# FFN stage: DMA transposes in place of TensorE transposes, x made two tiles ahead, the down product two tiles later

**Profiler page.** The page is one execution under the profiler, slowest core; times in us unless marked ns, Lnnn a source line. Parts: engine busy times, 40 slices in busy tenths (PEclk is TensorE's granted clock), DMA queues, the critical chain, the costliest instruction groups (busy, mean ns, idle before and its releaser), DMA issues. The chain is left out here.

```text
span 1431.5 us, 27068 instructions
## 1 busy us (share of the span) xinstructions
PE 1312.0 (92%) x9271; PEld 897.0 (63%) x9312; DVE 1060.4 (74%) x2008; ACT 699.0 (49%) x985; POOL 538.9 (38%) x686
## 2 busy tenths in 40 slices
PE   5999999996688999999999999988769999999998
PEld 4887878785666666677777777754424455555544
DVE  4566565765458888898888899887357777777775
ACT  3523233222316556655555555554336566666664
POOL 6343433301436677766666666663300000000000
PEclk9999999998769999999999999999889999999999
DMA  7656566433594555566666666651021111111110
GB/s 250 222 150 227 112 227 149 133 103 120 103 211 79 107 119 120 118 116 120 117 117 128 128 128 128 102 95 63 31 103 45 45 44 51 45 51 45 44 44 30
DMA packets 97705, 156.29 MB, mean 109 GB/s; under 512 B 13168, under 2 KB 47216, under 8 KB 96112
## 3 DMA queue, kind: packets, MB, share of 16 engines
q1 hardware_dynamic: 87664, 129.59, 37.7%
q0 software_dynamic: 7680, 25.17, 7.4%
q10 hardware_dynamic: 2304, 0.79, 0.5%
HBM read 107.53 MB, written 47.19 MB: 108 GB/s over the span
## 5 line engine op out<-in xcount | busy, mean ns | idle before, releaser
L733 ACT ACTIVATE stage<-a_ps 128x1536 f32<-128x1536 f32 x128 | 185.8, 1451 | 75.4 <-PE a_ps L898 75.3
L643 POOL TENSOR_SCALAR_AFFINE_SELECT stage<-stage 128x512 f32<-128x512 f32 x256 | 159.8, 647 | 59.2 <-ACT stage L733 55.8
L1005 DVE TENSOR_REDUCE a_mx<-a_ps 128x4 f32<-128x1024 f32 x128 | 156.2, 1220 | 4.9 <-PE a_ps L880 4.9
L1359 DVE SCALAR_TENSOR_TENSOR f_hh<-f_th,f_psA 128x512 f32<-128x512 f32 x128 | 87.7, 686 | 66.9 <-ACT f_th L1241 63.7
L1286 PE MATMUL f_psA<-wgq,f_xq 128*128 128x512 bf16 x503 | 130.5, 381 | 5.1 <-DVE f_hh L1359 2.5
L1286 PE MATMUL f_psA<-wuq,f_xq 128*128 128x512 bf16 x489 | 130.6, 383 | 1.2
L1241 ACT ACTIVATE f_th<-f_psA,f_sc 128x512 f32<-128x512 f32 x128 | 87.9, 687 | 75.9 <-PE f_psA L1286 70.7
L1298 PE MATMUL f_psD<-f_wdq,f_hq 128*128 128x512 bf16 x503 | 115.2, 379 | 1.2 <-ACT f_hq L1248 0.8
L253 PE MATMUL e_psY<-e_whi,e_xhi 128*128 128x512 f32 x384 | 107.3, 401 | 9.3 <-DVE e_xlo L366 9.3
L1002 DVE TENSOR_REDUCE a_mx<-a_ps 128x4 f32<-128x512 f32 x128 | 88.0, 687 | 37.0 <-PE a_ps L871 37.0
L285 ACT ACTIVATE e_sq<-e_y 128x512 f32<-128x512 f32 x32 | 20.2, 632 | 187.4 <-DVE e_y L371 187.4
(11 more groups left out here) (165 smaller groups left out, 2889.9 us busy)
## 6 DMA issues: line engine op xcount, KB each, us to landing
a_Q<-pq_scratch SPq DMA_DIRECT2D x192, 128.0 KB, 5.7
e_raw<-in_w_ffn SPq DMA_DIRECT2D x12, 1024.0 KB, 8.4
pq_scratch<-a_parts SPq DMA_DIRECT2D x32, 384.0 KB, 2.6
h_scratch<-e_h SPq DMA_DIRECT2D x32, 256.0 KB, 2.7
hb<-h_scratch SPq DMA_DIRECT2D x16, 512.0 KB, 6.2
stage<-h_scratch SPq DMA_DIRECT2D x16, 512.0 KB, 7.7
h_scratch<-stage SPq DMA_DIRECT2D x16, 512.0 KB, 7.1
f_hb<-h_scratch SPq DMA_DIRECT2D x32, 256.0 KB, 2.6
```

Of the source, the lines that this page charges most:

```text
L643: pool.affine_select(out=v, in_=v, compare_op=ALU.is_ge, fill=0.0, base=0, pattern=[[0, REP], [1, P]], channel_multiplier=-1).then_inc(cau ...
L733: act.activation(PR[:, g % 3, :], bank(TB, 3), ACT.Exp, scale=HD ** -0.5).then_inc(exp_set, 1)
L1005: dve.reduce_max(mx[:, 1, REP * g:REP * (g + 1)], bank(SB + 1, 2).rearrange("p (h k) -> p h k", h=REP), axis=AX.X)\
L1359: dve.scalar_tensor_tensor(hh[:, u % 2, n * D:(n + 1) * D], th[:, n % 2, :], 1.0, psA[:, UB + n % 2, :], ALU.add, ALU.mult).then_inc(hh_se ...
```

**Starting point.**

- median of 3 runs: 1431.79 us (1431.59 to 1433.75)
- the profiled execution's own time: 1433.46 us
- its span in the profile: 1431.5 us
- FFN stage, first product to end of span: 1050.7 to 1431.5 us
- TensorE busy, all stages: 1312.0 us (92%)
- VectorE busy: 1060.4 us (74%)
- ScalarE busy: 699.0 us (49%)

**Reference program.**

```python
def _quant_weight(w):
    scale = jnp.mean(jnp.abs(w)) + EPS
    return jnp.clip(jnp.round(w / scale), -1.0, 1.0) * scale

def _quant_act(x):
    scale = jnp.maximum(jnp.max(jnp.abs(x), axis=-1, keepdims=True), EPS) / 127.0
    return jnp.clip(jnp.round(x / scale), -128.0, 127.0) * scale

def bitlinear(x, w):
    return jnp.einsum('bsi,oi->bso', _quant_act(x), _quant_weight(w))

gate = jax.nn.sigmoid(bitlinear(x, w_gate))    # 512 -> 2048
up = bitlinear(x, w_up)                        # 512 -> 2048
out = bitlinear(gate * up, w_down)             # 2048 -> 512
# h = h + out, with x = _layernorm(h)
```

**Change tried.** The TensorE transposes, their identity and their PSUM tensors go. ScalarE now takes the 1536 off in SBUF (fp16 to bf16), x in one piece and h in two halves, and SyncE issues a DMA transpose of each piece from SBUF to SBUF. x is prepared two tiles ahead, and the down product of tile t stands in the middle of tile t + 2, between the second and third gate and up groups. VectorE's order within a tile changes, ScalarE's scaling of h is split in two and stands in the next tile, the residual is loaded a second time into a buffer of its own, and the down weights are loaded on ScalarE's queue. The semaphore increments on `held` stand between two waits and nothing waits for them.

```diff
...
-        idh = sb("f_idh", [P, P], F16)
         wdq = sb("f_wdq", [P, KF, D], BF16)
         stat = sb("f_stat", [P, 2, NT], F32)
         hsw = sb("f_hsw", [P, 3], F32)
         hb = sb("f_hb", [P, U, D], F32)
+        rb = sb("f_rb", [P, U, D], F32)
         xn = sb("f_xn", [P, D], F32)
         x16 = sb("f_x16", [P, 2, D], F16)
-        xq = sb("f_xq", [P, 2, KD, P], BF16)
+        xb = sb("f_xb", [P, 2, D], BF16)
+        xq = sb("f_xq", [P, U, KD, P], BF16)
         th = sb("f_th", [P, 2, D], F32)
         hh = sb("f_hh", [P, 2, FF], F32)
         mh = sb("f_mh", [P, NFF], F32)
-        h16 = sb("f_h16", [P, FF], F16)
-        hq = sb("f_hq", [P, KF, P], BF16)
+        h16 = sb("f_h16", [P, 2, HF], F16)
+        hs = sb("f_hs", [P, 2, HF], BF16)
+        hq = sb("f_hq", [P, 2, KF, P], BF16)
         sc = sb("f_sc", [P, U, 10], F32)
         psA = ctx.enter_context(nc.psum_tensor("f_psA", [P, 4, 512], F32))
-        psH = ctx.enter_context(nc.psum_tensor("f_psH", [P, 2, 1024], F16))
-        psX = ctx.enter_context(nc.psum_tensor("f_psX", [P, 1024], F16))
         psD = ctx.enter_context(nc.psum_tensor("f_psD", [P, 512], F32))
...
         def schedule(eng, it, start):
             start()
             for t in range(U):
-                it(t, t, 0, True, True, t > 0)
+                it(t, t, 0)
             with eng.Fori(1, NI - 1) as r:
                 for u in range(U):
-                    it(U * r + u, u, r, True, True, True)
-            for u in range(U):
-                it(NT - U + u, u, NI - 1, u < U - 1, True, True)
-            it(NT, 0, NI, False, False, True)
-
-        def before(u, r):
-
-            return (u - 1) % U, r if u else r - 1
+                    it(U * r + u, u, r)
+            for t in range(NT - U, NT + 2):
+                it(t, t % U, t // U)
+
+        def has(t, ahead):
+
+            return not isinstance(t, int) or 0 <= t + ahead < NT
+
+        def at(u, r, ahead):
+
+            return (u + ahead) % U, r + (u + ahead) // U
 
         @block.sync
         def _(sp):
             def load(t, u):
                 sp.dma_start(hb[:, u, :], h2_d[bass.ts(t, P), :]).then_inc(h_in[u], 16)
 
+            def turn_x(t, u):
+                sp.wait_ge(xb_set, t + 1)
+                sp.sem_inc(held, 1)
+                if not (isinstance(t, int) and t < U):
+                    sp.wait_ge(gu_ps, NFF * (t - U + 1))
+                sp.sem_inc(held, 1)
+                sp.dma_start_transpose(xq[:, u, :, :], xb[:, u % 2, :]).then_inc(xq_in[u], 16)
+
             def start():
                 for u in range(U - 1):
                     load(u, u)
-                sp.dma_start(wdq[:, :, :].rearrange("p (c k) n -> p c (k n)", c=KF // KD),
-                             wq_d[2 * D:, :].rearrange("(c p) n -> p c n", p=P)).then_inc(down_in, 16)
-
-            def it(t, u, r, nxt, here, prev):
-                pu, pr = before(u, r)
-                if prev:
-                    sp.wait_ge(o_set, t + 1)
-                    sp.dma_start(out_d[bass.ts(t - 1, P), :], hb[:, pu, :]).then_inc(stored[pu], 16)
-                if isinstance(t, int) and t + U - 1 >= NT:
-                    return
-                if prev:
-                    sp.wait_ge(stored[pu], 16 * (pr + 1))
-                load(t + U - 1, (u + U - 1) % U)
+                for t in range(2):
+                    turn_x(t, t)
+
+            def it(t, u, r):
+                if has(t, 0):
+                    if not (isinstance(t, int) and t < U):
+                        sp.wait_ge(stored[u], 16 * r)
+                        sp.sem_inc(held, 1)
+                    sp.dma_start(rb[:, u, :], h2_d[bass.ts(t, P), :]).then_inc(r_in[u], 16)
+                if has(t, 3):
+                    if not (isinstance(t, int) and t == 0):
+                        sp.wait_ge(x16_set, t)
+                        sp.sem_inc(held, 1)
+                    load(t + 3, (u + 3) % U)
+                if has(t, -1):
+                    s = (u - 1) % 2
+                    for b in range(2):
+                        sp.wait_ge(hs_set, 2 * (t - 1) + b + 1)
+                        sp.sem_inc(held, 1)
+                        if not (isinstance(t, int) and t < 3):
+                            sp.wait_ge(d_ps, t - 2)
+                        sp.sem_inc(held, 1)
+                        sp.dma_start_transpose(hq[:, s, 8 * b:8 * b + 8, :], hs[:, b, :]).then_inc(hq_in[s][b], 16)
+                if has(t, 2):
+                    turn_x(t + 2, (u + 2) % U)
+                if has(t, -2):
+                    pu, pr = at(u, r, -2)
+                    sp.wait_ge(o_set, t - 1)
+                    sp.sem_inc(held, 1)
+                    sp.dma_start(out_d[bass.ts(t - 2, P), :], rb[:, pu, :]).then_inc(stored[pu], 16)
 
             schedule(sp, it, start)
...
         @block.scalar
         def _(act):
-            def x_out(t, u):
-                act.wait_ge(xT_ps, t + 1)
-                act.activation(xq[:, u % 2, :, :].rearrange("p k n -> p (k n)"), psX[:, 0:D], ACT.Copy,
-                               bias=-HALF_RANGE).then_inc(xq_set, 1)
+            def x_down(t, u, r):
+                act.wait_ge(x16_set, t + 1)
+                if not (isinstance(t, int) and t < 2):
+                    v, q = at(u, r, -2)
+                    act.wait_ge(xq_in[v], 16 * (q + 1))
+                act.activation(xb[:, u % 2, :], x16[:, u % 2, :], ACT.Copy, bias=-HALF_RANGE).then_inc(xb_set, 1)
+
+            def h_up(t, u, b):
+                if b == 0:
+                    act.wait_ge(ih_set, t + 1)
+                if not (isinstance(t, int) and t == 0):
+                    act.wait_ge(hs_set, 2 * (t - 1) + b + 1)
+                act.activation(h16[:, b, :], hh[:, u % 2, b * HF:(b + 1) * HF], ACT.Copy, bias=HALF_RANGE,
+                               scale=sc[:, u, IH:IH + 1]).then_inc(h16_set, 1)
+
+            def h_down(t, u, r, b):
+                act.wait_ge(h16_set, 2 * t + b + 1)
+                if not (isinstance(t, int) and t == 0):
+                    s, n = (u - 1) % 2, 2 * r + u // 2 + (u % 2)
+                    act.wait_ge(hq_in[s][b], 16 * n)
+                act.activation(hs[:, b, :], h16[:, b, :], ACT.Copy, bias=-HALF_RANGE).then_inc(hs_set, 1)
 
             def start():
-                act.activation(idh[:, :], idf[:, :], ACT.Copy).then_inc(id_set, 1)
                 act.wait_ge(var_set, 1)
                 act.activation(stat[:, 0, :], stat[:, 1, :], ACT.Sqrt).then_inc(root_set, 1)
-                x_out(0, 0)
-
-            def it(t, u, r, nxt, here, prev):
+                for t in range(2):
+                    x_down(t, t, 0)
+                act.dma_start(wdq[:, :, :].rearrange("p (c k) n -> p c (k n)", c=KF // KD),
+                              wq_d[2 * D:, :].rearrange("(c p) n -> p c n", p=P)).then_inc(down_in, 16)
+
+            def it(t, u, r):
                 for n in range(NFF):
-                    if here:
+                    if has(t, 0):
                         act.wait_ge(gu_ps, NFF * t + n + 1)
                         act.wait_ge(hh_set, NFF * t + n + 1)
                         act.activation(th[:, n % 2, :], psA[:, GB + n % 2, :], ACT.Tanh,
                                        scale=sc[:, u, TG:TG + 1]).then_inc(th_set, 1)
-                    if prev and n == NFF - 2:
-                        for b in range(2):
-                            act.wait_ge(hT_ps, 2 * (t - 1) + b + 1)
-                            if b == 0:
-                                act.wait_ge(d_ps, t)
-                            act.activation(hq[:, 8 * b:8 * b + 8, :].rearrange("p k n -> p (k n)"), psH[:, b, :],
-                                           ACT.Copy, bias=-HALF_RANGE).then_inc(hq_set, 1)
-                if nxt:
-                    x_out(t + 1, u + 1)
-                if here:
-                    act.wait_ge(ih_set, t + 1)
-                    act.activation(h16[:, :], hh[:, u % 2, :], ACT.Copy, bias=HALF_RANGE,
-                                   scale=sc[:, u, IH:IH + 1]).then_inc(h16_set, 1)
+                    if has(t, -1):
+                        pu, pr = at(u, r, -1)
+                        if n < 2:
+                            h_up(t - 1, pu, n)
+                        if n in (1, 2):
+                            h_down(t - 1, pu, pr, n - 1)
+                    if n == 2 and has(t, 2):
+                        x_down(t + 2, (u + 2) % U, at(u, r, 2)[1])
 
             schedule(act, it, start)
...
         @block.tensor
         def _(pe):
-            def x_turn(t, u):
-                pe.wait_ge(x16_set, t + 1)
-                for k in range(KD):
-                    m = pe.transpose(psX[:, k * P:(k + 1) * P], x16[:, u % 2, k * P:(k + 1) * P], idh[:, :])
-                m.then_inc(xT_ps, 1)
-
-            def start():
-                pe.wait_ge(id_set, 1)
-                pe.wait_ge(start_sem, 1)
-                x_turn(0, 0)
-
-            def it(t, u, r, nxt, here, prev):
-                if here:
```

(171 more changed lines are left out.)

**Outcome.** Faster: a run takes 1.1% less time than it did.

The changed kernel takes 1416.58 us (median of 4 runs, 1414.18 to 1418.5) against 1431.69 us, a ratio of 0.9892 with a 95% interval of 0.9873 to 0.9911: 15.1 us faster. The profiled execution took 1414.18 us, its span is 1412.4 us.

What follows compares the result with a forecast made beforehand. The prediction took TensorE to bound the old kernel and a two-tile loop of waits, 10.8 us per tile, the new one. 1431.8 - 21 from the tiles + 6 from the edges = 1417 us, 8 in 10 within 1404 to 1455.

Steps and rivals of the forecast that it cites:

- TensorE bounds the kernel before: In a tile before the change, TensorE was taken as the limit: busy 11.42 of 11.47 us, at full clock.
- About 1.15 us of a tile leaves TensorE: In each tile, removing the 20 transposes was to take about 1.15 us of work off TensorE.
- The gain stops at 10.8 us, on a loop over two tiles: Waits through TensorE, tanh, conversions, scalars, half a scaling and VectorE's chain: 21.6 us over two tiles, 10.8 per tile.
- The gain of the tiles is 21 us: Over 31 tiles, going from 11.47 to 10.8 us per tile was to save 21 us.
- The edges give back 6 us: Start, last tile and tail were to cost about 6 us: 2.5, 2.5 and 1.3.
- The 2.5 us for a down product inside the last tile: Edge cost: the down product inside the last tile was to add 2.5 us.
- The tail: Edge cost at the stage's end: conversions and transfer were to add 1.3 us.
- The way in which it could have come out slower, transposes that land too late: h's second half landing in 6.4 us, against about 5.4 available, makes tiles 11.8 us, kernel 1448; chance of slower 0.32.

**Why the prediction was right, and where it was not.**

The forecast was 1417 us and the kernel takes 1416.58. Its centre, a tile of 10.8 us set by waits and not by TensorE, was measured at 10.79. Other steps missed, and two of them cancel: the tiles gave 1.4 us more than forecast and the edges took 2.1 us more. That the sum fell within half a microsecond is luck.

| stretch of the FFN stage, us | before | after | difference |
|---|---|---|---|
| first load to the first tile's scalars | 19.2 | 22.9 | +3.7 |
| from there to the last tile's scalars | 357.5 | 335.1 | -22.4 |
| last tile's scalars to the end | 11.0 | 15.4 | +4.4 |
| sum | 387.7 | 373.4 | -14.3 |

**The main cause.** The tile falls from 11.48 to 10.79 us because the change takes 20 transposes off TensorE and at the same time shortens the loop from VectorE's scalars over the scaling of h and the tanh back to VectorE. Neither alone does it. With 20 products of the same size put back on TensorE in the new order, the tile was 11.48 us again and the kernel 1440.45 us against 1434.62. With the transposes left out of the old order, the tile was still 11.27 us and the kernel took 1426.78 us against 1434.62. No run separates what each move of the new order (the split scaling, the tanh ahead of it, x two tiles ahead, the later down product) gives.

**TensorE bounds the kernel before.** Half right. It was busy 11.42 of 11.47 us, and that was taken for the one limit. The timeline of the same tile shows a second chain of nearly the same length: the whole scaling 2.00 us, the first tanh 0.69, then VectorE without an idle wait until the next scalars. With the transposes left out of the old order this chain alone gave a tile of 11.27 us, so TensorE by itself held only 0.21 us of the 11.48. The prediction came out because it worked out the new loops one by one and did not rest on the removed TensorE time.

**About 1.15 us of a tile leaves TensorE.** Right. With both loops opened on ScalarE (the second tanh ahead of the scalings, the conversion of x behind the fourth tanh) the tile is 10.37 us with TensorE busy 10.31 of it, 1.11 less than 11.48.

**The gain stops at 10.8 us, on a loop over two tiles.** Right, and shown: VectorE's second gated products stand 10.62 and 11.01 us apart, 21.63 us for two tiles where 21.6 was worked out. Step by step in the same trace, from the start of one tile's first product group (1210.87) to the same point two tiles later (1232.59), 21.72 us: TensorE 8.85 us where 8.6 was forecast; tanh, two conversions and tanh 2.76 for 3.2; gated product, maximum and scalars 2.73 for 2.6; half a scaling and tanh 1.76 for 1.7; VectorE to the third product 5.62 for 5.5. Half a scaling took 1.14 us and not 1.0, and the waits in a row overlapped a little. Opening one of the two single loops gave 10.65 or 10.61 us, opening both 10.37 us and 1406.14 us for the kernel.

**The gain of the tiles is 21 us.** It was 22.4. The 28 distances between the 3rd and the 31st tile gave 19.4, close to the 18.8 of 28 times the forecast 0.67; the first two, 22.6 us in place of 24.5, and the last, 10.4 in place of 11.5, gave more for each tile than the rest.

**The edges give back 6 us.** Too small: it was 8.1. At the start the first product comes 8.6 us after the first load and not 6.5, 2.1 us more where 2.5 were forecast; but another 1.6 us were not in the sum. VectorE now prepares the third x ahead of the first tile's third gated product, and TensorE stands idle 2.27 us meanwhile (first line below). The 2.5 us for a down product inside the last tile do not show as a term of their own: the last tile, 10.4 us, is no longer than the others, and in both kernels only the very last down product starts behind the last scalars. The tail was mis-sized at 1.3 us and costs 4.4. From the last scalars to the last down product it is 7.0 us in place of 4.1, over both half scalings, the first conversion and the first transpose in a row, and the product itself takes 4.93 us in place of 3.61, at a lower clock. The kernel after:

```profile
1058.97 1.02 PE L1311 MATMUL f_psA<-wgq,f_xq 128*128 128x512 bf16 x4 [2.27 <-DVE f_hh L1367]
...
1397.02 0.20 DVE L1416 TENSOR_SCALAR f_sc<-f_sc,sw 128x1 f32<-128x1 f32 x1
...
1397.26 2.19 ACT L1267 ACTIVATE f_h<-f_hh,f_sc 128x1024 f16<-128x1024 f32 x2 [2.67 <-DVE f_sc L1416]
...
1399.35 1.99 ACT L1275 ACTIVATE f_hs<-f_h 128x1024 bf16<-128x1024 f16 x2
1400.56 2.67 SPq L1240 DMA_TRANSPOSE f_hq<-f_hs  x2
...
1404.02 4.93 PE L1323 MATMUL f_psD<-f_wdq,f_hq 128*128 128x512 bf16 x16 [5.02 <-DMA f_hq<-f_hs]
```

The last scalars and the last down product of the kernel before:

```profile
1420.47 0.20 DVE L1373 TENSOR_SCALAR f_sc<-f_sc,sw 128x1 f32<-128x1 f32 x1
...
1424.59 3.61 PE L1298 MATMUL f_psD<-f_wdq,f_hq 128*128 128x512 bf16 x16 [0.76 <-ACT f_hq L1248]
```

**The way in which it could have come out slower, transposes that land too late.** It did not happen: they land 3.1 us after their issue, where the prediction gave the second half of h 5.4 us. With every half of h transposed twice the mean tile grew by 0.09 us only. The Trainium skill, "DMA: Bandwidth & Descriptors", section "Latency and other measured facts", gives a DMA transpose with a non-contiguous middle dimension 261 GB/s; by it 256 KB would take an estimated 1.0 us. The 3.1 us hold issue and landing as well and do not contradict it; no run here shows the transfer by itself.

**What to carry to other kernels.**

When an engine is busy for nearly the whole tile, look whether a closed loop of waits over other engines has the same length before counting on what its work gives back: follow the chain from one tile's scalars to the next. Work out each loop of the new order, also those over two tiles, and take the longest as the tile. Here opening one of two nearly equal loops gave 0.14 to 0.18 us of a tile and opening both 0.42, and the DMA that was covered in the steady tiles was paid in full in the tail.

**What the runs showed of the hardware.**

SyncE takes 1.24 us to issue a transpose of 128x1024 and 1.19 us for one of 128x512, where it takes 0.34 us for a plain load of 256 KB: twice the size added 0.05 us. With 3 transposes and 3 plain transfers per tile, about 4.8 us of SyncE's 10.8 are issuing. The packets under 512 B rose from 13168 to 98672; the 20.97 MB that are transposed over the 85504 added ones make 245 B each.

TensorE's clock fell in the pause that the new order opened in the tail. That tail, by windows (window, length, busy time and count of TensorE, its weight loads, VectorE, ScalarE and GpSimd, then the granted clock, the DMA share and GB/s):

```profile
1399.00:1404.00 5.00, 0.00 (x0) 0.01 (x1) 0.75 (x1) 2.34 (x3) 0.00 (x0) 0.93 0.46 85
1404.00:1406.80 2.80, 2.78 (x7) 1.01 (x8) 0.00 (x0) 0.00 (x0) 0.00 (x0) 0.51 0.45 129
1406.80:1409.00 2.20, 2.15 (x10) 0.78 (x8) 0.01 (x1) 0.00 (x0) 0.00 (x0) 1.00 0.00 0
```

After 5 us without a product the next ones ran at a granted clock of 0.51, the 1.2 GHz level, their weight loads about 0.43 us apart, and the rest at the full 2.4 GHz. A drop early in the stage stands in both kernels and is not the change's: after, TensorE was idle 2.31 us and the stretch from 1068.8 to 1072.3 us had 0.51; before, it was idle 2.54 us ahead of 1066.65 and the stretch from 1067.5 to 1070.9 us had 0.52. Another pause of the kernel after, 2.27 us ahead of 1058.97, was followed by the full clock. Before, TensorE turned h's blocks in the middle of the tail, had waits of only 2.0 and 0.76 us around them, and its last 16 products ran at a clock of 1.00. The Trainium skill, "TensorE: Matmul & The Clock Gate", section "What's actually happening", names the same two levels and says that activity releases the lower one; the trace agrees, with 0.51 and 1.00. The 1.3 us that the last down product grew by are what it cost there; in the variants with the same tail the product took up to 6.20 us, 2.6 more than before.
